# Reordering VectorE's slot tables among the late weight splits, and ScalarE's last exponential ahead of four stores

## Chip, core and metric

The kernel runs on one core of a Trainium2 chip. The metric is the device time of one launch in microseconds. Each median is over a few launches of the same program.

## What is computed

A graph layer and then a mixture of experts, each on layer-normalised rows and each added to its input:

```
x = x + elu((A_hat @ layernorm(x)) @ w)        # 4096 nodes x 256; A_hat = D^-1/2 (adj + I) D^-1/2, adj dense 4096 x 4096
logits = layernorm(x) @ gate_w + gate_b        # 8 experts, top 2, softmax over the two
h = relu(einsum("bsh,ehf->bsef", layernorm(x), w1) + b1)      # w1: 8 x 256 x 512
x = x + sum_e weight_e * (einsum("bsef,efh->bseh", h, w2) + b2)   # w2: 8 x 512 x 256
```

Everything is float32 in accuracy: each operand is split into a high part (rounded to fp32r) and a low part (the rest), and a product is three matmuls.

## The kernel before, in words

There are two blocks with a barrier between them. `graph_layer` (about 506 us of the trace) multiplies the adjacency in 64 blocks of 512 x 512, adds, normalises the rows, picks two experts for each row, and writes three things to DRAM: the normalised rows (`rows`), the sums x2 (`out`), and the notes, an 8-byte record for each pair of row and expert at a place that sorts them by expert. `experts` then runs over 71 slots (`SLOTS`) of 128 rows: it gathers rows by `ids`, applies one expert's two matrices, and scatter-adds into `out` by `dst`. It can't start before `ids`, `dst`, `gates`, `tile_expert` and `due` are in SBUF, which VectorE's `tables()` writes at the very end of `graph_layer`.

The order on each engine is written out by hand, engine by engine, and semaphores join them. The change is in what stands behind the last adjacency product, where four things go on at once:

- **Weights.** Sixteen matrices of 128 x 1024 (`MATRICES`, numbers 0 to 15; 0 to 7 are the `w1` of the eight experts, 8 to 15 their `w2`, the last that of expert 2) are fetched by SP into staging buffers, ScalarE rounds each into its high part (`high_part`, L863) and VectorE subtracts to get its low part (`low_part`, L1217). Numbers 3 to 15 come late. Their staging place follows `STAGED`: 9, 10, 11 and 12 reuse the places of 3 to 6, 13 that of 7, 14 that of 8 and 15 that of 9, so SP fetches 13, 14 and 15 only when the low parts of 7, 8 and 9 are done. `high_part(n)` waits for the fetch, `low_part(n)` for the high part. Number 15 also has to wait (`rows_gone`) for the last `out` stores, since its low part goes where the last sums lay.
- **Stores.** ScalarE itself issues the last two pairs of stores (`store(left)`, `store(right)`, L892 and L893): 256 KB of `rows` and 256 KB of `out` each. All of its later instructions are queued behind these issues.
- **Routing of the last strip.** VectorE: `choose`, then `rank`, then `slots` (where each expert's slots begin), `beside_places(0)` and `(1)` with a few TensorE matmuls behind each (L1434), `loose_rows`, `own_places` (24 one-hot tables, eight triples, which TensorE multiplies as they come, L1441), `owners` (which slot a page belongs to), TensorE (L1446, L1449), `lone_slots_copied`, TensorE (L1453), the last matmuls (L1457) on the notes, `free_rows` and `tables`. `slots` needs ScalarE's last exponential (`weigh(routes[-1])`, L850), which needs the difference that `choose` makes.
- **Notes.** GpSimd sends the notes of the earlier strips with indirect DMAs (L728), waits until they have landed, and loads the whole table back (`paged`, L767). TensorE's L1457 waits for that load.

`AFTER` is a tuple of four groups of late low parts; VectorE makes group 0 behind `choose(routes[-2])`, group 1 behind `order(routes[-2])`, group 2 behind `rank(routes[-1])`, and group 3 amid and behind the tables. SP ends the block only when all stores have landed.

Of the kernel before, what the change touches and what calls it, by code (L numbers as in the profile page):

```python
# [70 lines left out]
LEAVES = (42, 45, 48, 50, 53, 56, 60)  # L71
ROUTES = [(7, 6), (5, 4), (1,), (0,), (3,), (2,)]
BY_POOL = ()
AFTER = ((3,), (4, 5, 6), (7, 8, 9, 10), (11, 12, 13, 14, 15))
STAGES = 6

BIASES = 8
# [23 lines left out]
class Chain:  # L101
# [5 lines left out]
    def step(self, ins):  # L107
        self.n += 1
        ins.then_inc(self.sem, 1)
        self.eng.wait_ge(self.sem, self.n)  # L110
# [238 lines left out]
def graph_layer(nc, ctx, x, adj, adj_rows, w, gate_w, gate_b, b1, b2, const, rows, notes, added_to, consts, at_const, acc,  # L349
                ids, dst, gates, tile_expert, due, raw, weights, spare, b1a, b2a):  # L350
    plan = Plan()
    units, routes, ending = plan.units, plan.routes, plan.ending
# [94 lines left out]
    def lane_hot(n):  # L447
        return eb[:, n // 2, n % 2 * P:(n % 2 + 1) * P]

    def slot_hot(n):  # L450
        at = hots_at + n % SLOT_HOTS * 2 * SLOTS
        return room[:, at:at + 2 * SLOTS].rearrange("p (d q) -> p d q", d=2)
# [92 lines left out]
    def of_unit(ap, unit):  # L545
        return ap[unit.tile * P:(unit.tile + unit.count) * P, :].rearrange("(t p) c -> p t c", p=P)

    def pairs_by(u):

        return sum(v.count for v in units[:u]) // YT  # L550
# [9 lines left out]
    def low_by(n):  # L560

        mine = [k for k in range(n + 1) if MATRICES[k][2] != "high" and (k in BY_POOL) == (n in BY_POOL)]
        return low_by_p if n in BY_POOL else low_by_v, len(mine)
# [11 lines left out]
    def staged(n):  # L575
        where = stage_of(n)[0]
        return where if len(where.shape) == 2 else where.rearrange("p h i -> p (h i)")
# [14 lines left out]
    def rows_gone(eng, n):  # L592

        second, e, _ = MATRICES[n]
        for unit in units if second else ():
            if unit.tile // SUB == e:
                stored = (last_stored[1], 16 * 2) if unit in units[-2:] else (x2_stored[unit.u % 2], 16 * (unit.u // 2 + 1))
                eng.wait_ge(*stored)
                eng.wait_ge(xh_ready, unit.u + 1)

    def parts_free(e):

        return end.n if e // (E // 4) % 2 == 0 else end.n + 1

    def matrix(n):

        second, e, what = MATRICES[n]
        src = (weights.w2 if second else weights.w1)[e]
        parts_of = (weights.w2r, weights.w2l) if second else (weights.w1r, weights.w1l)
        high, low = (v[:, e].rearrange("p k f -> p (k f)") for v in parts_of)  # L610
        return src, passing[:, 1] if what == "low" else high, low
# [158 lines left out]
    def _(act):  # L770
# [68 lines left out]
        def turned_rows(unit):  # L839
            for q in range(unit.count // YT):  # L840
                m = pairs_by(unit.u) + q
                act.wait_ge(xh_turned, m + 1)
                if m >= 2:
                    act.wait_ge(logits_made, m - 1)
                act.activation(xht[:, m % 2, :], ps_x[:, m % 2, :], ACT.Copy).then_inc(xht_ready, 1)

        def weigh(unit):

            act.wait_ge(diff_ready, unit.u + 1)
            act.activation(col[:, 1, 0:unit.count], col[:, 0, 0:unit.count], ACT.Exp).then_inc(exp_ready, 1)  # L850

        def high_part(n):
            _, high, _ = matrix(n)
            second, e, what = MATRICES[n]
            act.wait_ge(weights_loaded[n], 16)
            if what == "low":
                act.wait_ge(*low_by(n - 1))
                act.wait_ge(weights_high, n)
            elif second:
                act.wait_ge(block_done, parts_free(e))  # L860
            else:
                act.wait_ge(block_done, 1 + max(b.n for b in plan.mult if b.j == e))
            act.activation(high, staged(n), ACT.Copy).then_inc(weights_high, 1)  # L863
# [26 lines left out]
        def store(unit):  # L890
            act.wait_ge(xh_ready, unit.u + 1)
            act.dma_start(of_unit(rows, unit), xh[:, unit.u % 2, 0:unit.count, :]).then_inc(last_stored[0], 16)  # L892
            act.dma_start(of_unit(added_to, unit), acc[:, unit.tile:unit.tile + unit.count, :]  # L893
                          ).then_inc(last_stored[1], 16)

        left, right = units[-2:]
        late = iter(range(len(BETWEEN), len(MATRICES)))
# [9 lines left out]
        normalise_rows(right)  # L907
        turned_rows(left)
        turned_rows(right)
        store(left)  # L910
        store(right)
        for n in range(3):
            high_part(next(late))
        weigh(routes[-1])
        for n in late:
            high_part(n)

# [1 line left out]
    def _(dve):  # L919
# [195 lines left out]
        def rank(unit):  # L1115

            n = unit.count
            dve.wait_ge(rank_made, unit.u + 1)
            step(dve.tensor_tensor(lg[:, 0:n, :], ps_rank[:, unit.tile:unit.tile + n, :],
                                   region[:, 0:1, :].broadcast_to([P, n, E]), ALU.add))  # L1120
            step(dve.tensor_tensor(region[:, 0, :], region[:, 0, :], ps_new, ALU.add))
# [33 lines left out]
        def loose_rows():  # L1155

            dve.wait_ge(loose_made, 2)
            dve.tensor_scalar(loose[:, :], ps_loose, consts[:, at_const["row"]], -1.0, ALU.subtract, ALU.add
                              ).then_inc(loose_ready, 1)

        def own_places(unit):

            for k in range(2):
                for t in range(unit.count):
                    n, tile = k * unit.count + t, unit.tile + t
                    lane, slot = spot[:, 0, k, t:t + 1], spot[:, 1, k, t:t + 1]
                    dve.tensor_scalar(lane_hot(n), consts[:, at_const["lane"]], lane, None, ALU.is_equal)
                    if n >= SLOT_HOTS:
                        dve.wait_ge(hots_used, n - SLOT_HOTS + 1)
                    dve.tensor_scalar(slot_hot(n)[:, 0, :], consts[:, at_const["tile"]], slot, number[:, tile:tile + 1],  # L1170
                                      ALU.is_equal, ALU.mult)
                    dve.tensor_scalar(slot_hot(n)[:, 1, :], consts[:, at_const["tile"]], slot, heavy[:, k, t:t + 1],
                                      ALU.is_equal, ALU.mult).then_inc(hots_made, 1)

        def owners():

            pick = room[:, E * NT:E * NT + 6 * E].rearrange("p (c k e) -> p c k e", c=2, k=3)
            dve.wait_ge(loose_turned_made, 1)
            dve.tensor_copy(loose_turned, ps_turned)
            step(dve.tensor_scalar(ex[:, 2, :], ex[:, 2, :], 1.0, None, ALU.is_le))  # L1180
            step(dve.tensor_tensor(pick, page_hot[:, :, :].unsqueeze(2).broadcast_to([P, 2, 3, E]),
                                   ex[:, 0:3, :].unsqueeze(1).broadcast_to([P, 2, 3, E]), ALU.mult))
            step(dve.tensor_reduce(find[:, 0:2, :], pick, AX.X, ALU.add))
            dve.tensor_tensor(lone[:, :, :], page_hot[:, :, :], find[:, 0:2, 2:3].broadcast_to([P, 2, E]), ALU.mult)
            step(dve.tensor_scalar(find[:, 2, 0:2], find[:, 0:2, 0], page_at[:, :], None, ALU.add))
            step(dve.tensor_tensor(find[:, 3, 0:2], find[:, 2, 0:2], find[:, 0:2, 1], ALU.is_ge))
            step(dve.scalar_tensor_tensor(find[:, 2, 0:2], find[:, 3, 0:2], float(P), find[:, 2, 0:2], ALU.mult, ALU.add))
            for k in range(2):
                last = dve.tensor_scalar(owner[:, k, :], consts[:, at_const["tile"]], find[:, 2, k:k + 1], None, ALU.is_equal)
            last.then_inc(owner_ready, 1)  # L1190
# [22 lines left out]
        def low_part(n):  # L1213
            _, high, low = matrix(n)
            dve.wait_ge(weights_high, n + 1)
            rows_gone(dve, n)
            dve.tensor_tensor(low, staged(n), high.bitcast(F32), ALU.subtract).then_inc(low_by_v, 1)  # L1217
# [40 lines left out]
        choose(routes[-2])  # L1258
        for n in AFTER[0]:
            low_part(n)  # L1260
        order(routes[-2])
        for n in AFTER[1]:
            low_part(n)
        choose(routes[-1])
        rank(routes[-1])
        for n in AFTER[2]:
            low_part(n)
        slots(routes[-1])
        beside_places(0)
        for n in AFTER[3][:1]:  # L1270
            low_part(n)
        beside_places(1)
        for n in AFTER[3][1:2]:
            low_part(n)
        loose_rows()
        own_places(routes[-1])
        owners()
        for n in AFTER[3][2:3]:
            low_part(n)
        lone_slots_copied()  # L1280
        for n in AFTER[3][3:]:
            low_part(n)
# [493 lines left out]
```

## Time and profile before

| | us |
|---|---|
| median of 3 runs | 793.74 (792.78 to 794.36) |
| the profiled execution | 791.89 |
| its span in the trace | 790.1 |
| of it `graph_layer` to the barrier | 505.8 |
| PE busy | 719.0 |
| DVE busy | 544.0 |
| ACT busy | 391.2 |
| POOL busy | 306.2 |

The profiled execution took 1.8 us more than the span of its instructions, and 1.85 us less than the median. PE is TensorE, DVE VectorE, ACT ScalarE, POOL GpSimd; q1 is SP's DMA queue, q10 ScalarE's and q0 GpSimd's. Times in the rows are microseconds from the start of the span. A busy share over the whole span says little here: what matters is which wait ends last between the last adjacency product (449 us) and the barrier.

### The profile page before, as it was taken

The page shows a single profiled execution, that of the slowest core. Times are in us where ns is not written, and L with a number is a line of the kernel's source. Part 1 is how long each engine was busy: PE and PEld are TensorE (multiplying, and loading weights), DVE is VectorE, ACT ScalarE, POOL GpSimd, SP SyncE. Part 2 cuts the span into 40 slices and gives each one's busy share as a digit, 9 for nine tenths or more (in the row PEclk, how much of TensorE's full clock was granted, in tenths as well). Part 3 has the DMA queues.
Part 4 walks back from the last instruction along what each step waited for, and adds up shares of the span by engine and source line. Part 5 has one row for each costly group of instructions (what it writes and reads, how often), then busy time and mean ns, then how long its engine had stood idle before and what let it go on. Part 6 is the DMA issues. An engine that isn't in the chain of part 4 may idle for free. (4 is left out here: it accounts for less than half of the span.)

```text
span 790.1 us, 16311 instructions
## 1 busy us (share of the span) xinstructions
PE 719.0 (91%) x5475; PEld 680.8 (86%) x5476; DVE 544.0 (69%) x1082; ACT 391.2 (50%) x549; POOL 306.2 (39%) x413
## 2 busy tenths in 40 slices
PE   6999999999999999999999830699999999999993
PEld 6999999999999999999999820478888888888883
DVE  4778886876777657867776775556766766767662
ACT  5969766446455635776546443023333334334331
POOL 4000000000000000325588771237687777877863
PEclk9999999999999999999999955589999999999998
DMA  9999998657875748776887699114444444444432
GB/s 324 400 415 419 416 417 342 223 214 277 324 255 178 260 186 328 264 263 228 228 171 168 166 267 202 33 36 76 73 67 77 69 67 73 74 68 75 71 58 34
DMA packets 52520, 155.80 MB, mean 197 GB/s; under 512 B 7056, under 2 KB 32784, under 8 KB 39920
## 3 DMA queue, kind: packets, MB, share of 16 engines
q1 hardware_dynamic: 35776, 134.79, 49.1%
q0 software_dynamic: 15600, 19.21, 15.0%
q10 hardware_dynamic: 1088, 1.05, 0.5%
q8 instruction: 36, 0.59, 0.3%
q14 instruction: 20, 0.16, 0.1%
HBM read 137.01 MB, written 18.01 MB: 196 GB/s over the span
## 5 line engine op out<-in xcount | busy, mean ns | idle before, releaser
L1327 PE MATMUL ps_prod<-w1r,w2r 128*128 128x256 f32 x1472 | 270.1, 284 | 1.9 <-DVE w1l L997 1.7
L1327 PEld LDWEIGHTS ps_prod<-w1r,w2r 128*128 128x128 f32 x1472 | 231.1, 192 | 2.3 <-DVE w2r L972 2.1
L1327 PE MATMUL ps_prod<-w1l,w2r 128*128 128x256 f32 x736 | 208.2, 283 | 0.0
L972 DVE TENSOR_TENSOR w2r<-raw,w2r 128x2048 fp32r<-128x2048 f32 x53 | 121.4, 2290 | 78.1 <-ACT w2r L795 78.1
L795 ACT ACTIVATE w2r<-raw 128x2048 fp32r<-128x2048 f32 x53 | 101.5, 1914 | 123.9 <-PE ps_prod L1327 80.8
L1327 PEld LDWEIGHTS ps_prod<-w1l,w2r 128*128 128x128 f32 x736 | 141.2, 192 | 0.0
L1585 POOL DMA_INDIRECT out<-yo,dst x71 | 112.8, 1588 | 37.6 <-ACT yo L1614 31.0
L1327 PE MATMUL ps_x<-w1r,w2r 128*128 128x256 f32 x576 | 105.7, 284 | 2.4 <-DVE w1l L997 1.6
L1609 ACT ACTIVATE hr<-ps_ht 128x512 fp32r<-128x512 f32 x71 | 42.4, 597 | 117.9 <-PE ps_ht L1700 117.9
L1327 PEld LDWEIGHTS ps_x<-w1r,w2r 128*128 128x128 f32 x576 | 90.5, 192 | 2.7 <-issue 1.8
L1628 DVE TENSOR_TENSOR h<-ps_h,b1a 128x512 f32<-128x512 f32 x71 | 77.7, 1095 | 20.5 <-PE ps_h L1669 20.1
L1692 PE MATMUL ps_o<-w2r,hr 128*128 x284 | 85.9, 302 | 3.7 <-issue 2.1
L1570 POOL DMA_INDIRECT xg<-rows,ids x71 | 70.6, 995 | 39.8 <-issue 20.8
L1327 PE MATMUL ps_x<-w1l,w2r 128*128 128x256 f32 x288 | 81.5, 283 | 0.0
L1692 PE MATMUL ps_o<-w2l,hr 128*128 x284 | 80.4, 283 | 0.0
L1692 PE MATMUL ps_o<-w2r,hl 128*128 x284 | 80.2, 282 | 0.0
L728 POOL DMA_INDIRECT notes<-note,place x56 | 70.0, 1249 | 22.1 <-issue 16.5
L1648 DVE SCALAR_TENSOR_TENSOR hl<-ps_ht,hr 128x512 fp32r<-128x512 f32 x71 | 49.1, 691 | 38.8 <-ACT hr L1609 38.8
L738 POOL TENSOR_TENSOR rp<-rp 128x4 f32<-128x4 f32 x18 | 5.3, 296 | 163.1 <-DVE rp L1051 162.1
L1669 PE MATMUL ps_h<-w1r,xgr 128*128 x142 | 62.9, 443 | 3.3 <-issue 2.3
L753 POOL MEMSET eb<- 128x256 f32 x1 | 0.3, 312 | 169.0 <-DVE w1l L997 169.0
L1692 PEld LDWEIGHTS ps_o<-w2r,hr 128*128 128x128 f32 x284 | 53.8, 190 | 11.2 <-issue 6.1
(217 smaller groups left out, 1354.5 us busy)
## 6 DMA issues: line engine op xcount, KB each, us to landing
raw<-adj_in SPq DMA_DIRECT2D x53, 1024.0 KB, 8.4
raw<-adj_rows_in SPq DMA_DIRECT2D x20, 1024.0 KB, 11.2
spare_r<-adj_rows_in SPq DMA_DIRECT2D x9, 1024.0 KB, 8.6
spare_l<-adj_in SPq DMA_DIRECT2D x7, 1024.0 KB, 9.5
spare_l<-adj_rows_in SPq DMA_DIRECT2D x6, 1024.0 KB, 13.0
ring_end<-w_in SPq DMA_DIRECT2D x9, 512.0 KB, 12.4
acc<-x_in SPq DMA_DIRECT2D x8, 512.0 KB, 11.8
spare_r<-adj_in SPq DMA_DIRECT2D x4, 1024.0 KB, 11.0
```

Source lines behind the costliest of these rows:

```text
L728: pool.indirect_dma_start(notes, bass.IndirectOffsetOnAxis(ap=to, axis=0), note[:, route.u % NOTES, k, n, :], None).then_inc(notes_sent[ro ...
L738: step(pool.tensor_tensor(tmp, r, r, ALU.mult))
L795: act.activation(ar[:, b.n % 2, :, :], ring(b.slot), ACT.Copy).then_inc(a_high, 1)
L972: dve.tensor_tensor(al[:, b.n % 2, :, :], ring(b.slot), ar[:, b.n % 2, :, :].bitcast(F32), ALU.subtract).then_inc(a_low, 1)
L1327: last = pe.matmul(halves[b.group.half][:, i, :], lhs, rhs, start=(b.first and sub == 0 and i % 2 == 0 and q == 0), stop=(b.closes and sub ...
L1570: pool.indirect_dma_start(xg[:, q % RG, :], None, rows, bass.IndirectOffsetOnAxis(ap=ids[:, q:q + 1].bitcast(U32), axis=0)).then_inc(xg_lo ...
L1585: pool.indirect_dma_start(out, bass.IndirectOffsetOnAxis(ap=dst[:, q:q + 1].bitcast(U32), axis=0), yo[:, q % 2, :], None, compute_op=ALU.a ...
L1609: act.activation(hr[:, k, :], ps_ht[:, k, :], ACT.Relu).then_inc(h_high, 1)
L1628: dve.tensor_tensor(h.rearrange("p (c f) -> p f c", c=KF), ps_h[:, k, :].rearrange("p (f c) -> p f c", c=KF), b1a[:, bass.ds(e, 1), :].rea ...
L1648: dve.scalar_tensor_tensor(hl[:, k, :], ps_ht[:, k, :], 0.0, hr[:, k, :].bitcast(F32), ALU.max, ALU.subtract).then_inc(h_low, 1)
L1669: last = pe.matmul(ps_h[:, k, :], lhs, rhs, start=(c == 0 and n == 0), stop=(c == KC - 1 and n == 2))
L1692: last = pe.matmul(ps_o[:, 1 - k, 0:C], lhs, rhs, start=(c == 0 and n == 0), stop=(c == KF - 1 and n == 2))
```

## The change

On VectorE, group 2 of the low parts is cut from four matrices to two, so `slots`, and all that follows, come two low parts earlier. The seven low parts of group 3 are dealt out otherwise: none between the `beside_places`, one ahead of `own_places`, one ahead of `owners`, one ahead of `lone_slots_copied`, and four behind it. On ScalarE, the high parts of 7 and 8 and the last exponential stand ahead of the four stores; before, three high parts and the exponential stood behind them. No instruction is added or removed.

```diff
-AFTER = ((3,), (4, 5, 6), (7, 8, 9, 10), (11, 12, 13, 14, 15))
+AFTER = ((3,), (4, 5, 6), (7, 8), (9, 10, 11, 12, 13, 14, 15))
@@ scalar
         turned_rows(left)
         turned_rows(right)
+        for n in AFTER[2]:
+            high_part(next(late))
+        weigh(routes[-1])
         store(left)
         store(right)
-        for n in range(3):
-            high_part(next(late))
-        weigh(routes[-1])
         for n in late:
             high_part(n)
@@ vector
         slots(routes[-1])
         beside_places(0)
-        for n in AFTER[3][:1]:
-            low_part(n)
         beside_places(1)
-        for n in AFTER[3][1:2]:
-            low_part(n)
         loose_rows()
+        low_part(AFTER[3][0])
         own_places(routes[-1])
+        low_part(AFTER[3][1])
         owners()
-        for n in AFTER[3][2:3]:
-            low_part(n)
+        low_part(AFTER[3][2])
         lone_slots_copied()
         for n in AFTER[3][3:]:
             low_part(n)
```

VectorE around `beside_places`, as the difference of its instruction order (a minus is a row of before, a plus one of the change; `w2l` is a low part, `xe<-consts,beside` is `beside_places`, L1158 is `loose_rows`, L1167 and L1170 begin `own_places`):

```order
 L1145 RECIPROCAL heavy<-col 128x4
 L1146 TENSOR_TENSOR heavy<-heavy,col 128x4
-L1152 TENSOR_TENSOR xe<-consts,beside 128x1024
+L1152 TENSOR_TENSOR xe<-consts,beside 128x1024 x2
+L1158 TENSOR_SCALAR consts<-ps_y,consts 128x8
 L1217 TENSOR_TENSOR w2l<-ring_end,w2r 128x1024
-L1152 TENSOR_TENSOR xe<-consts,beside 128x1024
-L1217 TENSOR_TENSOR w2l<-ring_end,w2r 128x1024
-L1158 TENSOR_SCALAR consts<-ps_y,consts 128x8
 L1167 TENSOR_SCALAR eb<-consts,spot 128x128
 L1170 TENSOR_SCALAR xe<-consts,spot,number 128x71
```

The two low parts that stood between and behind the `beside_places` (numbers 11 and 12) are gone from there, and one (number 9) stands between `loose_rows` and `own_places`.

VectorE at the end of `owners` (L1187 and L1189) and at `lone_slots_copied` (L1195), up to `free_rows` (L1201):

```order
 L1187 SCALAR_TENSOR_TENSOR find<-find 128x2
 L1189 TENSOR_SCALAR xe<-consts,find 128x71 x2
-L1217 TENSOR_TENSOR w2l<-sum_v,w2r 128x1024
+L1217 TENSOR_TENSOR w2l<-ring_end,w2r 128x1024
 L1195 COPY xe<-ps_y 8x71
-L1217 TENSOR_TENSOR w2l<-sum_v,w2r 128x1024
+L1217 TENSOR_TENSOR w2l<-ring_end,w2r 128x1024
+L1217 TENSOR_TENSOR w2l<-sum_v,w2r 128x1024 x2
 L1217 TENSOR_TENSOR w2l<-ring_end,w2r 128x1024
 L1201 TENSOR_SCALAR consts<-ps_x,number 128x71
```

Four low parts (12 to 15) stand now between `lone_slots_copied` and `free_rows`, where two (14 and 15) stood.

ScalarE around the stores (L863 is a high part, L850 the exponential, L892 and L893 the issues of the stores; L845 the last copies of turned rows):

```order
 L845 ACTIVATE sum_v<-ps_x 128x512 x2
+L863 ACTIVATE w1r<-sum_v 128x1024
+L863 ACTIVATE w2r<-sum_v 128x1024
+L850 ACTIVATE col<-col 128x4
 L892 DMA rows<-xh 128x2x256
 L893 DMA out<-acc 128x2x256
 L892 DMA rows<-xh 128x2x256
 L893 DMA out<-acc 128x2x256
-L863 ACTIVATE w1r<-sum_v 128x1024
-L863 ACTIVATE w2r<-sum_v 128x1024
-L863 ACTIVATE w2r<-ring_end 128x1024
-L850 ACTIVATE col<-col 128x4
```

The exponential stood behind three high parts and four issues, the third of which (number 9) waits for a fetch; now it stands ahead of the issues.

## Rows read from the trace of the kernel before

**Rows 1.** Timeline of VectorE (start us, busy us, engine, line, operation, releaser of the idle time).
```profile
469.25 0.16 DVE L1121 TENSOR_TENSOR region<-region,ps_y 128x8 f32<-128x8 f32 x1
...
479.18 1.23 DVE L1217 TENSOR_TENSOR w2l<-ring_end,w2r 128x1024 fp32r<-128x1024 f32 x1 [5.54 <-ACT w2r L863]
...
484.20 0.16 DVE L1129 TENSOR_TENSOR ex<-region 128x8 f32<-128x8 f32 x1
...
487.88 1.22 DVE L1152 TENSOR_TENSOR xe<-consts,beside 128x1024 bf16<-128x1024 f32 x1
...
492.43 0.22 DVE L1158 TENSOR_SCALAR consts<-ps_y,consts 128x8 f32<-128x8 f32 x1
492.57 0.28 DVE L1167 TENSOR_SCALAR eb<-consts,spot 128x128 f32<-128x128 f32 x1
...
497.75 0.27 DVE L1179 COPY xe<-ps_y 8x128 f32<-8x128 f32 x1
...
499.69 1.22 DVE L1217 TENSOR_TENSOR w2l<-sum_v,w2r 128x1024 fp32r<-128x1024 f32 x1
501.45 0.22 DVE L1195 COPY xe<-ps_y 8x71 f32<-8x71 f32 x1 [0.54 <-PE ps_y L1449]
501.60 1.20 DVE L1217 TENSOR_TENSOR w2l<-sum_v,w2r 128x1024 fp32r<-128x1024 f32 x1
502.73 1.21 DVE L1217 TENSOR_TENSOR w2l<-ring_end,w2r 128x1024 fp32r<-128x1024 f32 x1
...
504.44 0.23 DVE L1206 TENSOR_SCALAR ids<-ps_x 128x71 int32<-128x71 f32 x1 [0.31 <-PE ps_x L1457]
```

**Rows 2.** Timeline of ScalarE and its DMA queue (ACTq), same columns.
```profile
463.47 0.40 ACTq L892 DMA_DIRECT2D rows<-xh  x1
...
468.71 1.27 ACTq L893 DMA_DIRECT2D out<-acc  x1
470.09 1.06 ACT L863 ACTIVATE w1r<-sum_v 128x1024 fp32r<-128x1024 f32 x1 [6.03 <-issue]
...
478.09 1.06 ACT L863 ACTIVATE w2r<-ring_end 128x1024 fp32r<-128x1024 f32 x1 [6.00 <-DMA ring_end<-w_in]
...
492.86 1.06 ACT L863 ACTIVATE w2r<-ring_end 128x1024 fp32r<-128x1024 f32 x1 [0.67 <-DMA ring_end<-w_in]
```

**Rows 3.** Timeline of TensorE, same columns.
```profile
489.16 0.37 PE L1434 MATMUL ps_y<-counted,xe 128*128 128x1 bf16 x8 [20.17 <-DVE xe L1152]
...
502.36 1.98 PE L1457 MATMUL ps_x<-xe 128*128 128x71 f32 x8
```

**Rows 4.** Timeline of GpSimd, same columns.
```profile
441.07 2.96 POOL L728 DMA_INDIRECT notes<-note,place  x1 [0.30 <-issue]
...
476.20 0.97 POOL L728 DMA_INDIRECT notes<-note,place  x1 [0.30 <-issue]
489.07 0.79 POOL L767 DMA_DIRECT2D xe<-notes  x1 [11.90 <-issue]
```

**Rows 5.** DMA queues of 470 to 492 us: packets, MB, share of 16 engines.
```profile
q1 hardware_dynamic: 1029, 3.79, 74.3%
q10 hardware_dynamic: 1083, 1.05, 18.9%
...
xe<-notes POOLq DMA_DIRECT2D x1, 256.0 KB, 4.2
```

**Rows 6.** ScalarE's queue and issues, 463 to 470 us (count, KB each, us to landing).
```profile
q10 hardware_dynamic: 2, 0.00, 0.1%
...
out<-acc ACTq DMA_DIRECT2D x2, 256.0 KB, 23.4
```

**Rows 7.** GpSimd's DMA issue of 476 to 489 us, same columns.
```profile
notes<-note,place POOLq DMA_INDIRECT x1, 12.3
```

**Rows 8.** Windows of TensorE: busy us (instructions), granted clock, DMA share, GB/s.
```profile
516.00:520.00 4.00, 4.00 (x15) 0.50 0.11 33
520.00:524.00 4.00, 4.00 (x28) 0.95 0.00 0
```

## Prediction

> **What bounds the kernel now.** I read the stretch between the last adjacency product and the barrier (449 to 505.8 us) engine by engine in the timelines, then the DMA queues of the same stretch. VectorE closes the block: its tables start at 504.44 [rows 1], and the barrier follows 1.32 us later, at 505.76. Backwards from there it has hardly any idle time until 484.20, where `slots` starts. Ahead of `slots` it waited 5.54 us for the high part of matrix 9 [rows 1], which waited 6.00 us for its fetch [rows 2], and then again for number 10. So `slots` stood behind two low parts that hang on DMA. Its own inputs were there long before: the rank was done at 469.41 (469.25 + 0.16) [rows 1], and the exponential needs only what `choose` gives. TensorE had nothing at all for 20.17 us until the first `beside_places` table came [rows 3]. The DMA queues are what runs meanwhile: from 470 to 492 us q1 (SP's fetches) takes 74.3% of the 16 engines and q10 (the four stores) 18.9% [rows 5]. The last fetch lands at 492.8, since the high part of 15 starts at 492.86 behind a wait for it [rows 2]; the read-back of the notes is issued at 489.07 [rows 4] and lands 4.2 us later [rows 5], at 493.3. The block goes on for 12.5 us after that with work of VectorE and TensorE alone, and little of that work depends on what landed last.
>
> **The change, step by step.** The work is the same, so the question is how early each piece can stand. Starts in the changed kernel:
>
> Rank ends at 469.41. The low parts of 7 and 8 follow at once, because their high parts no longer stand behind the stores (the first of them started at 470.09 after 6.03 us of store issues, [rows 2]; now it can start those 6.03 earlier). One low part costs 1.13 (501.60 to 502.73) [rows 1]; two end at 471.7. The exponential is ready by 468.9, ahead of `slots`.
>
> `slots`: 484.20 to 487.88 is 3.68 [rows 1], so `beside_places(0)` at 475.4. Its TensorE matmuls start 1.28 later and take 0.37 (489.16 against 487.88) [rows 1, 3], 1.65 and a hand-over of 0.05. This round was half covered by low part 11; now VectorE waits it out, about 0.5 twice: second table at 477.1, `loose_rows` at 478.8. It takes 0.14 (492.43 to 492.57) [rows 1]. Then low part 9, whose high part ended at 479.15 (478.09 + 1.06) [rows 2]: 478.94 by VectorE, 479.18 by the fetch. The two meet, so this low part is where it was [rows 1], and with it the fetch of 15 that it releases. From here all is VectorE's own work.
>
> `own_places` starts at 480.3 and takes 5.18 (492.57 to 497.75) [rows 1]: 485.5. Low part 10: 486.6. `owners`, 1.94 (497.75 to 499.69) [rows 1]: 488.6. Low part 11 follows; the high parts of 10 to 14 stand between the last two rows of ScalarE [rows 2], and where they end now, each is done 0.6 us or more before I need it. From the end of `owners` to `lone_slots_copied` TensorE sets 1.76 (499.69 to 501.45) [rows 1], so 490.3, and 0.15 more. Low parts 12 to 15 at 490.5, 491.6, 492.8 and 493.9; the high part of 15 ends at 493.92 (492.86 + 1.06) [rows 2], so the last is on time within 0.05. It started at 502.73 before: 8.8 us earlier.
>
> TensorE's last matmuls took 1.98 from 502.36 [rows 3]. They can start at 493.3, when the notes have landed: 9.0 earlier. They end at 495.3, and VectorE's `free_rows` at 495.4. Tables at 495.4 against 504.44, barrier at 496.7 against 505.76: 9.0.
>
> So three things meet within half a microsecond: VectorE's chain, the fetch of 15, the notes. All three have to be on time, and a landing of 4.2 us may well differ by a fraction of itself, so I take 0.6 off; that is a choice and no row. **Gain 8.4.** The stage of experts behind the barrier is unchanged and moves as a whole.
>
> Costed at nothing: the stores. Their issues move from 463.47 to 468.9, behind the exponential, 5.4 us later. The issues cost ScalarE 6.5 us (463.47 to 469.98) [rows 2], so they end at about 475.4; the cover is the wait for the fetch of 9, which ends at 478.09 [rows 2]: 2.7 to spare. If it is used up, low part 9 and all behind it slip one for one. The bytes are not dearer later: q10 moved 2 packets before 470 [rows 6], so the stores issued from 463.5 on really ran from 470 to 492 [rows 5]. The queues are full in that time (74.3 and 18.9 are 93% of it), so what q10 does not take early q1 takes, and all together ends at the same 492 to 493. It matters, since low part 15 waits for the last store.
>
> **A rule against it.** From 470 to 492 us q1 moved 1029 packets and q10 1083 [rows 5]: one for one, though q1's are nearly four times as large. The last two `out` stores took 23.4 us from issue to landing [rows 6]. The Trainium skill ("DMA: Bandwidth & Descriptors", section "Queues, rings and completion order") says that each DMA engine takes turns between the queues that have work, a packet at a time. By that rule the trace agrees, and a store of so many small packets can't be hurried while SP's queue is full; this is the first rival. By the row alone, with q1 empty near the end, the rest of q10 goes at once: the sum stays 8.4.
>
> **The rivals.**
>
> *Stores land late.* The last store is issued 5.4 later, at 474.1 (468.71 + 5.4), and takes its 23.4 again [rows 2, 6]: 497.5. Low part 15 starts there and not at 493.9: 3.6 later, gain 9.0 - 3.6 = 5.4. Against it: q1's packets run out by 492, and what is left of q10 (18.9% of 22 us is 4.2 us for all 1083 packets) then takes at most 1 to 2 us. Time 786.5 by the profiled execution, 788.3 as a median. Chance 0.15.
>
> *Notes land late.* The send at 441.07 took 2.96, where the usual is 0.97 [rows 4], and a subtraction of VectorE ran beside it. VectorE now runs `slots` and both `beside_places` during the last sends, where it idled. One or two sends longer by 2.0 each move the read-back, and TensorE's last matmuls with it: gain 9.0 - 2.0 = 7.0, or 5.0 for two. In the Trainium skill ("SBUF — State Buffer", section "SBUF: two separate sides") this is a lock: an instruction of VectorE with two SBUF inputs can hold the port pair that it shares with GpSimd for its whole length. By that rule the first `beside_places`, 1.22 long, would hold up one send. For it: that row; against it: the sends beside the low parts of 7 and 8 were not lengthened. The last send needs 12.3 to land [rows 7], which is what GpSimd's 11.90 of waiting [rows 4] is. 784.9 to 786.9 profiled, 786.7 to 788.7 as a median. Chance 0.12.
>
> *The clock.* The granted clock is 0.50 (1.2 GHz) through the whole stretch and still in the window that ends at 520, and 0.95 in the next [rows 8], so that it rises to full (2.4 GHz) at about 520.4, 14.6 us behind the barrier. At 0.50 a 4 us window holds 15 instructions, in the next it holds 28 [rows 8], so each us of low clock loses 13/28 = 0.46. If the clock rises at the same absolute time as before, 9 us later relative to the barrier, 4.2 are lost: gain 4.8, 787.1 profiled, 788.9 as a median. Chance 0.1. If it rises right at the barrier, up to 14.6 x 0.46 = 6.7 more is gained: chance 0.05 for any large part of it.
>
> *Slower.* The same mechanism farther out: TensorE now has its one-hot matmuls at 480 to 486, then gaps, then 5 us of nothing around the barrier. If that kept the clock low for longer than 9.0 / 0.46 = 20 us beyond its old distance of 14.6, the kernel would be slower; for 25 us it would be 2.5 slower, 796.2 as a median. Nothing in the trace shows such a thing: the clock rose after TensorE had been busy without a gap for the whole window ahead (4.00 of 4.00) [rows 8]. Chance 0.03.
>
> *No change.* Fetches 9 to 15 come later by as much as VectorE gains, or the ScalarE issues last past 478 by 9. They would have to take 15.5 and not 6.5, with q1 no fuller than before. Chance 0.05: 793.7.
>
> **Numbers.** Forecast case (gain 7.2 to 9.8): chance 0.5. By the profiled execution 791.89 - 8.4 = 783.5; that execution stood 1.85 under the median of 793.74, so the median should be 785.3. The range goes from 783.0 (the forecast's 9.8, and 1 for a slight help by the clock) to 789.2 (the clock rival, with 0.3 of spread); it leaves out the last two cases and the tails, 0.15 to 0.2. A measurement of this kernel tells 0.2%, 1.6 us, from no change. Faster than that 0.91, within 0.05, slower 0.04.
>
> **What would show it.** Right: `slots` at about 471.7 on VectorE and no wait of 5.54 ahead of low part 9; the first L1434 on TensorE at 476.7; stores issued at 468.9; low part 15 at 494 with its releaser the high part; L1457 at 493.3; barrier at 496.7; full clock at about 511.4. Wrong: low part 15 released by a store, or the read-back issued after 490 (a rival each), the high part of 9 started behind the issues, or full clock later than 514.

## The result, and the profile after

| | median, us | ratio to before |
|---|---|---|
| before | 794.05 (792.78 to 794.92, 4 runs) | |
| changed | 784.69 (782.48 to 788.12, 4 runs) | 0.9863, 95% interval 0.983 to 0.9897 |
| changed, second set, own runs of before | 784.44 against 791.34 | 0.9902, 0.9865 to 0.9938 |
| changed, third set, another chip | 801.97 against 810.28 | 0.9896, 0.9856 to 0.9936 |

The change makes the kernel faster: by 1.0 to 1.4% in the ratios, and by 9.4, 6.9 and 8.3 us in the medians of the three sets. The profiled execution took 782.48 us, 9.41 less than that of before, with a span of 780.7.

A thing to watch in all that follows: the last adjacency product ends at a slightly different time in each trace (the rank ends at 469.41 before, at 470.35 here), so places are best counted from the end of the rank. "Fetch 9" is short for the fetch of matrix 9, and the "chain" of VectorE is its row of instructions from the rank to the tables. VectorE after the change (same columns as in [rows 1]; its own functions keep their line numbers, TensorE's are three lower than before):

```profile
470.19 0.16 DVE L1121 TENSOR_TENSOR region<-region,ps_y 128x8 f32<-128x8 f32 x1
470.38 1.22 DVE L1217 TENSOR_TENSOR w1l<-sum_v,w1r 128x1024 fp32r<-128x1024 f32 x1
...
472.66 0.16 DVE L1129 TENSOR_TENSOR ex<-region 128x8 f32<-128x8 f32 x1
...
476.67 1.22 DVE L1152 TENSOR_TENSOR xe<-consts,beside 128x1024 bf16<-128x1024 f32 x1
478.36 1.23 DVE L1152 TENSOR_TENSOR xe<-consts,beside 128x1024 bf16<-128x1024 f32 x1 [0.47 <-PE ps_y L1431]
480.06 0.23 DVE L1158 TENSOR_SCALAR consts<-ps_y,consts 128x8 f32<-128x8 f32 x1 [0.47 <-PE ps_y L1431]
480.89 1.23 DVE L1217 TENSOR_TENSOR w2l<-ring_end,w2r 128x1024 fp32r<-128x1024 f32 x1 [0.61 <-ACT w2r L863]
482.04 0.28 DVE L1167 TENSOR_SCALAR eb<-consts,spot 128x128 f32<-128x128 f32 x1
...
488.36 0.27 DVE L1179 COPY xe<-ps_y 8x128 f32<-8x128 f32 x1
...
492.05 0.22 DVE L1195 COPY xe<-ps_y 8x71 f32<-8x71 f32 x1 [0.54 <-PE ps_y L1446]
...
495.61 1.21 DVE L1217 TENSOR_TENSOR w2l<-ring_end,w2r 128x1024 fp32r<-128x1024 f32 x1
...
497.05 0.23 DVE L1206 TENSOR_SCALAR ids<-ps_x 128x71 int32<-128x71 f32 x1
```

Where [rows 1] has the wait of 5.54 ahead of low part 9, and `slots` behind it at 484.20, `slots` now starts at 472.66, 2.3 us behind the rank. The two waits of 0.47 at the beside tables are new, and the wait ahead of low part 9 is 0.61. The tables start at 497.05.

ScalarE and its queue (ACTq), against [rows 2]: the high parts of 7 and 8 start at 464.88, the exponential stands at 469.60 ahead of the four issues, and the next high part waits for fetch 9 and not for the issues.

```profile
464.88 1.05 ACT L863 ACTIVATE w1r<-sum_v 128x1024 fp32r<-128x1024 f32 x1
...
469.60 0.21 ACT L850 ACTIVATE col<-col 128x4 f32<-128x4 f32 x1 [2.72 <-DVE col L1087]
469.60 0.40 ACTq L892 DMA_DIRECT2D rows<-xh  x1
...
472.31 1.42 ACTq L893 DMA_DIRECT2D out<-acc  x1
479.81 1.06 ACT L863 ACTIVATE w2r<-ring_end 128x1024 fp32r<-128x1024 f32 x1 [10.00 <-DMA ring_end<-w_in]
...
493.35 1.06 ACT L863 ACTIVATE w2r<-ring_end 128x1024 fp32r<-128x1024 f32 x1 [0.50 <-DMA ring_end<-w_in]
```

TensorE (against [rows 3]) has its first beside matmuls at 477.95, and its last ones wait for the read-back of the notes:

```profile
477.95 0.38 PE L1431 MATMUL ps_y<-counted,xe 128*128 128x1 bf16 x8 [8.03 <-DVE xe L1152]
...
494.88 1.98 PE L1454 MATMUL ps_x<-xe 128*128 128x71 f32 x8 [1.85 <-DMA xe<-notes]
```

GpSimd (against [rows 4]): one send beside VectorE's low part 7 took 1.67, the last stands at 477.83, the read-back at 490.91.

```profile
470.77 1.67 POOL L728 DMA_INDIRECT notes<-note,place  x1 [0.30 <-issue]
...
477.83 0.97 POOL L728 DMA_INDIRECT notes<-note,place  x1 [0.31 <-issue]
490.91 0.79 POOL L767 DMA_DIRECT2D xe<-notes  x1 [12.11 <-issue]
```

The DMA queues from 470 to 492 us (packets, MB, share; then issues with KB and us to landing; against [rows 5] and [rows 6]):

```profile
q1 hardware_dynamic: 1030, 3.83, 83.5%
q10 hardware_dynamic: 908, 0.88, 16.2%
...
out<-acc ACTq DMA_DIRECT2D x2, 256.0 KB, 21.5
```

TensorE's windows at the rise of the granted clock (busy us, instructions, clock, DMA share, GB/s; against [rows 8]):

```profile
504.00:508.00 4.00, 3.18 (x10) 0.55 0.27 70
508.00:512.00 4.00, 4.00 (x29) 1.00 0.11 33
```

The difference of the two profiled executions comes out as a sum. From the end of the rank to the barrier: 505.76 - 469.41 = 36.35 before, 498.36 - 470.35 = 28.01 after, 8.34 gained. The adjacency stage ended 0.94 later, which the change can't have done: it stands behind that stage, and with the same program the rank ended at 469.45 in e0. The experts' stage took 284.3 before and 282.3 after, 2.0 gained. 8.34 - 0.94 + 2.0 = 9.4, which is the measured 9.41.

### The profile page after: what moved, and what is told of

It reads as the page before. It is cut to its first block and busy times, and to the rows that moved or that the text cites. A ratio compares the mean times of both kernels' runs of the same rounds, so it can differ in the third digit from the quotient of the medians.

```text
span 780.7 us, 16311 instructions
## 1 busy us (share of the span) xinstructions
PE 720.8 (92%) x5475; PEld 682.5 (87%) x5476; DVE 544.4 (70%) x1082; ACT 391.4 (50%) x549; POOL 306.9 (39%) x413
## 5 line engine op out<-in xcount | busy, mean ns | idle before, releaser
L1582 POOL DMA_INDIRECT out<-yo,dst x71 | 112.8, 1588 | 34.1 <-ACT yo L1611 27.5
L1625 DVE TENSOR_TENSOR h<-ps_h,b1a 128x512 f32<-128x512 f32 x71 | 77.8, 1096 | 19.3 <-PE ps_h L1666 18.8
## 6 DMA issues: line engine op xcount, KB each, us to landing
raw<-adj_rows_in SPq DMA_DIRECT2D x20, 1024.0 KB, 11.4
spare_r<-adj_in SPq DMA_DIRECT2D x4, 1024.0 KB, 11.4
```

The costliest lines, as they stand in the source:

```text
L1582: pool.indirect_dma_start(out, bass.IndirectOffsetOnAxis(ap=dst[:, q:q + 1].bitcast(U32), axis=0), yo[:, q % 2, :], None, compute_op=ALU.a ...
L1625: dve.tensor_tensor(h.rearrange("p (c f) -> p f c", c=KF), ps_h[:, k, :].rearrange("p (f c) -> p f c", c=KF), b1a[:, bass.ds(e, 1), :].rea ...
```

## The experiments

The first set, with both kernels, stands above. e0 to e3 ran on one chip, e4 to e6 on another and e7 and e8 on a third, each with its own runs of the kernel before, and the changed kernel itself did not run beside e4 to e6. So a ratio of one chip is set against a ratio of another only roughly.

All places are counted from the end of the rank; "gather" is the first gather of the experts' stage, 0.7 us behind the barrier. "Stage" is from there to the end of the span, "rise" the time from the gather to full granted clock.

| kernel | fetch 9 used | tables | gather | stage | rise |
|---|---|---|---|---|---|
| before | 8.7 | 35.0 | 37.0 | 283.7 | 14.0 |
| changed | 9.5 | 26.7 | 28.7 | 281.7 | 8.5 |
| e0, changed again | 5.2 | 25.7 | 27.7 | 283.9 | 13.0 |
| e1, VectorE's part alone | 8.0 | 29.6 | 31.6 | 282.2 | 8.5 |
| e2, ScalarE's part alone | 5.2 | 31.2 | 33.2 | 284.1 | 13.9 |
| e3, stores first | 6.2 | 25.7 | 27.7 | 284.4 | 13.4 |
| e4, stores behind fetch 9 | 9.9 | 27.1 | 29.1 | 282.1 | 7.3 |
| e5, TensorE kept busy | 9.5 | 27.6 | 29.6 | 281.8 | 7.6 |
| e6, stores left out | 8.3 | 25.7 | 27.7 | 283.8 | 12.4 |
| e7, tables first (other chip) | 12.1 | 25.7 | 27.7 | 284.4 | 13.8 |
| e8, changed, third look (other chip) | 11.2 | 28.5 | 30.6 | 284.0 | 13.1 |

"Fetch 9 used" is the start of the high part that waits for it.

### e0: the changed kernel again

> The changed kernel again, for a closer interval and a second trace. In its first trace the barrier came 7.4 us earlier than before, and 8.3 us earlier when both are counted from the end of the rank, and the experts' stage behind the barrier was 2.0 us shorter, its clock having risen 9.4 us behind the barrier and not 14.6. Theory 1 (the reordering gives 8.3, the clock's share is chance): barrier 28 us behind the end of the rank again (27.5 to 28.8), the stage behind it anywhere from 281.5 to 285, median of times 8 to 10 us under the kernel before, and scattered more than before. Theory 2 (the new order itself brings the clock up sooner): the stage is 282.3 again within 0.3 and the clock again rises 9 to 10 us behind the barrier.

Time 784.44 against 791.34, ratio 0.9902 (0.9865 to 0.9938). The rank ended at 469.45 and the tables came 25.7 us behind it; in this execution fetch 9 was used at 5.2 and no wait for it was left.

```profile
474.60 1.06 ACT L863 ACTIVATE w2r<-ring_end 128x1024 fp32r<-128x1024 f32 x1 [5.69 <-DMA ring_end<-w_in]
```

The barrier came at 27.0, half a us sooner than theory 1 had it, and the medians differ by 6.9 us where it had 8 to 10. The clock rose 13.0 behind the gather and the stage took 283.9, as before the change. So theory 2 is out and theory 1 holds in the main: the 2.0 us that the stage gave in the first trace are not the order's, since the same program showed both.

Why fetch 9 was so much later in the first trace is seen only in part. There SP's queue moved 30 packets, 0.11 MB, in the 3 us from 471.35 to 474.35; in e0, in the same 3 us counted from the rank, it moved 272 packets, 1.04 MB. GpSimd's queue moved 8 and 89. Both went slow together for some us in the first trace, and what made them slow stays open.

### e1: VectorE's part alone

```diff
-        for n in AFTER[2]:
-            high_part(next(late))
-        weigh(routes[-1])
         store(left)
         store(right)
+        for n in range(3):
+            high_part(next(late))
+        weigh(routes[-1])
```

> VectorE's new order, ScalarE's old one: stores, three high parts, then the exponential. Theory 1 (the exponential is needed amid slots): slots starts at 473.5 in the times of the trace of before, stops ahead of its last three instructions until the exponential at 479.3, which stands behind high part 9; the beside tables come at 479.9, the chain behind them has the same lengths, the tables are written 4.9 us earlier than before and not 9.0. About half the gain, 4 to 6 us by the barrier. Theory 2 (the place of the exponential is worth nothing, the gain is VectorE's order): 8 to 9 us by the barrier.

Time 788.27 against 791.34, ratio 0.9954 (0.9928 to 0.998). VectorE starts `slots` at 473.71 and stops ahead of its last three instructions:

```profile
473.71 0.16 DVE L1129 TENSOR_TENSOR ex<-region 128x8 f32<-128x8 f32 x1
...
476.66 0.17 DVE L1142 SCALAR_TENSOR_TENSOR spot<-spot 128x8 f32<-128x8 f32 x1
480.07 0.17 DVE L1144 TENSOR_SCALAR col<-col 128x4 f32<-128x4 f32 x1 [3.24 <-ACT col L850]
```

The 3.24 us are the wait for the exponential, which stands behind high part 9. Theory 1: 5.4 us are gained by the gather (37.0 to 31.6), where the whole change gives 8.3 and 9.3, and in the medians 3.1 where it gives 6.9 on the same chip.

### e2: ScalarE's part alone

The kernel before, with the two high parts and the exponential ahead of the stores as in the change.

> ScalarE's new order (two high parts and the exponential ahead of the stores), VectorE's old one. Theory 1 (VectorE waits for fetches 9 and 10 ahead of slots whatever ScalarE does): low parts 7 and 8 are 1.8 us earlier, the wait ahead of low part 9 grows from 5.5 to about 7, slots stays where it was, barrier within 0.7 of before, 0 us plus or minus 1. Theory 2 (later stores let the fetches through sooner): fetches 9 and 10 land 1 to 3 us earlier and the gain is as much.

Time 790.49 against 791.34, ratio 0.9983 (0.9957 to 1.0008): by the times no difference. In the trace VectorE still has its two waits ahead of `slots`:

```profile
477.22 1.23 DVE L1217 TENSOR_TENSOR w2l<-ring_end,w2r 128x1024 fp32r<-128x1024 f32 x1 [3.92 <-ACT w2r L863]
480.69 1.23 DVE L1217 TENSOR_TENSOR w2l<-ring_end,w2r 128x1024 fp32r<-128x1024 f32 x1 [2.25 <-ACT w2r L863]
481.83 0.16 DVE L1129 TENSOR_TENSOR ex<-region 128x8 f32<-128x8 f32 x1
```

The trace itself shows the gather 3.9 us sooner than before, so theory 1 missed there (it had the wait ahead of low part 9 grow to 7, and it was 3.92), and theory 2 had 1 to 3: the fetches came 3.5 us sooner than in the trace of before. But e0 and the first trace of the change, one program, differ by 4.3 us in that same landing (5.2 and 9.5), so one trace can't make it the work of the order, and the times don't. Whether ScalarE's part alone gives 1 us stays open.

### e3: the stores first, as they were

```diff
+        store(left)
+        store(right)
         for n in AFTER[2]:
             high_part(next(late))
         weigh(routes[-1])
-        store(left)
-        store(right)
```

> The changed kernel, but the four stores are issued ahead of high parts 7 and 8 and the exponential, as they were in the kernel before. Theory 1 (the store issues only hold ScalarE for 6 us): high part 7 ends at 471.2, low part 7 starts 1.8 us later than in the changed kernel, and of this 1.5 are left at the barrier: gain 1.5 us less than the changed kernel's. Theory 2 (stores sooner are stores landed sooner, and the last low part waits for them): nothing lost, or up to 1 us won. Theory 3 (the stores are served in step with the fetches, so sooner stores delay the fetch of 9): the high part of 9 is later than in the changed kernel.

Time 785.54 against 791.34, ratio 0.9905 (0.9873 to 0.9936): not told apart from the changed kernel (0.9902), and the tables at 25.7 as in e0. ScalarE's queue:

```profile
466.30 0.40 ACTq L892 DMA_DIRECT2D rows<-xh  x1
...
469.68 0.76 ACTq L893 DMA_DIRECT2D out<-acc  x1
470.55 1.06 ACT L863 ACTIVATE w1r<-sum_v 128x1024 fp32r<-128x1024 f32 x1 [3.66 <-issue]
...
472.45 0.19 ACT L850 ACTIVATE col<-col 128x4 f32<-128x4 f32 x1
```

The four issues took 4.1 us here, not 6.5, and the rank ended at 472.25, 5.95 behind the first issue. High part 7 was done at 471.61, ahead of the rank, so the low parts of 7 and 8 waited for nothing, and the exponential at 472.45 was done before `slots` began at 474.57. Theory 1 had a loss that needs issues of 6.5 us; with 4.1 there is none. Theory 3 isn't borne out: fetch 9 was used at 6.2, between the 5.2 and 9.5 of the changed kernel. e1 and e3 differ only in the place of high part 9 and the exponential. So what counts in ScalarE's part is that the exponential stands ahead of the wait for fetch 9; that it stands ahead of the stores is worth nothing that these times show.

### e4: the stores behind fetch 9

```diff
         weigh(routes[-1])
+        high_part(next(late))
         store(left)
         store(right)
```

> The changed kernel, but the four stores stand one place further back, behind high part 9, so that ScalarE issues them only when fetch 9 has landed (475 to 480 us in the traces so far). Theory 1 (stores alone catch up when SP's queue has run dry, so their place hardly matters up to some point): the last store lands at 496 to 498, low part 15 waits up to 3 us for it, barrier 29 to 31 us behind the end of the rank where the changed kernel had 27.7 and 28.7. Theory 2 (stores go in step with the fetches the whole way, 22 us for their 1083 packets): landed at about 504, barrier 36 us behind the rank, all of the gain lost.

Time 783.54 against 794.51, ratio 0.9879 (0.9827 to 0.9931). The stores were issued 16 us later than in the kernel before, and took half as long to land (issues of 463 to 502 us in the second fence: KB and us to landing):

```profile
479.64 0.40 ACTq L892 DMA_DIRECT2D rows<-xh  x1
...
481.53 0.51 ACTq L893 DMA_DIRECT2D out<-acc  x1
```

```profile
rows<-xh ACTq DMA_DIRECT2D x2, 256.0 KB, 11.4
out<-acc ACTq DMA_DIRECT2D x2, 256.0 KB, 12.0
```

11.4 and 12.0 us where it was 23.4 [rows 6]. SP, which waits for them, was through 3.5 us before the barrier, 24.9 behind the rank; in the changed kernel it was through 24.2 behind it. No low part waited for a store. This is theory 1, and better than it: it had the last store at 496 to 498 and the barrier at 29 to 31 behind the rank, and the barrier came at 28.4. In these traces, stores that share the engines with a full queue take as long as that queue lasts, and stores issued late catch up when it runs dry: from 489.78 to 490.78 q10 moved 285 packets here, and q1 28. The tables come 1.4 us later than in e0, which is the wait of 1.33 for the high part of 9, whose fetch landed late in this trace.

### e5: TensorE kept busy around the barrier

```diff
+        pe.wait_ge(weights_high, 8)
+        pe.wait_ge(acc_added, len(plan.groups) + 1)
+        busy(4)
         pe.wait_ge(owner_ready, 1)
...
+        busy(2)
         pe.wait_ge(notes_loaded, 16)
...
         last.then_inc(slots_made, 1)
+        busy(2)
...
+        for _ in range(7):
+            pe.matmul(ps_o[:, 0, :], weights.w1r[:, 0, 0, 0:P], weights.w1r[:, 0, 0, :], start=True, stop=True,
+                      skip_group_check=True)
```

Here `busy(n)` is n matmuls of 128 x 512 of `w1r` into `ps_prod`, and the last lines stand at the start of the experts' block.

> The changed kernel with matmuls of no use (fp32r, 128 x 512) in TensorE's waits: four ahead of the owners' matmuls, two ahead of the last ones, two behind them, and seven at the start of the experts' block, ahead of the first gathered rows. So far the granted clock rose 8.5 us behind the first gather in two traces (stage of experts 281.7 and 282.2) and 13.0 to 14.0 behind it in four (283.7 to 284.4). Theory 1 (TensorE's gaps around the barrier hold the clock down): it rises within 5 us of the first gather, the stage takes 279.5 to 281.5, and the time is 2 to 3 us under the changed kernel. Theory 2 (the rise has other causes): 8.5 or 13.5 again, 281.7 or 284, the time unchanged or up to 0.5 longer.

Time 786.47 against 794.51, ratio 0.9892 (0.9844 to 0.994): no better than the ratios of the changed kernel (0.9863 to 0.9902). The windows show something that no other trace has:

```profile
484.00:488.00 4.00, 4.00 (x14) 0.50 1.10 209
488.00:492.00 4.00, 3.20 (x18) 0.65 0.97 251
492.00:496.00 4.00, 1.10 (x4) 0.77 0.51 171
496.00:500.00 4.00, 3.29 (x11) 0.50 0.00 0
...
504.00:508.00 4.00, 3.28 (x8) 0.52 0.32 98
508.00:512.00 4.00, 3.14 (x21) 1.00 0.11 33
```

With 4.00 and 3.20 us of work in two windows the clock had already risen to full ahead of the barrier, and by the mean of 0.77 of the next window it fell again at about 494, in TensorE's wait of 3.00 us for the notes (493.2 to 496.2). It then rose 7.6 us behind the gather, no sooner than in e4 (7.3), which has no added matmuls. The stage took 281.8, over theory 1's 281.5 and at theory 2's 281.7, so theory 1 is not borne out. What decides between a rise near 8 and one near 13.5 stays open. TensorE's work behind the gather doesn't: in the four windows of 1 us from 5 to 9 behind it, e1 has 1.00, 1.00, 0.86 and 0.33 us of work and rose at 8.5, and e8 has 1.00, 1.00, 0.90 and 0.28 and rose at 13.1.

This is also the one trace of the new order in which the notes set the end. Their read-back was issued 21.1 behind the rank, the last matmuls started at 496.18, and VectorE waited 1.50 for them ahead of the tables.

### e6: the stores left out

The four stores are gone from ScalarE's end and stand at the start of the kernel, which delays all that follows: the rank ends at 485.59.

> The changed kernel with the four late stores left out; the same four go out at the very start with rows of x in them (so the last strip's rows of the output are not the reference's), which delays the start by some us. Only what lies between the end of the rank and the barrier counts. Theory 1 (VectorE's own chain of 25.7 us from the rank to the tables is what is left, the stores take about 4 us of the DMA engines): the last fetch lands 3 to 4 us sooner behind the rank, the barrier only 0 to 0.5 sooner than in the better of the two traces of the changed kernel (27.7). Theory 2 (DMA still bounds this stretch): the barrier comes 2 us sooner or more, 25.5 or less.

There is one execution, and its time as a whole says nothing here. VectorE's low part 9 and the tables:

```profile
495.12 1.21 DVE L1221 TENSOR_TENSOR w2l<-ring_end,w2r 128x1024 fp32r<-128x1024 f32 x1
...
511.26 0.23 DVE L1210 TENSOR_SCALAR ids<-ps_x 128x71 int32<-128x71 f32 x1
```

The tables start 25.7 us behind the rank and the gather comes at 27.7: the same as e0 and e3 to a tenth, with no store in the stretch at all. The fetches were not sooner (the high part of 15 starts 21.6 behind the rank, in e0 20.7), so that part of theory 1 missed. Its main part holds: the order leaves a chain of VectorE of 25.7 us, and DMA only adds to it where a landing is late. Fetch 9 was used at 8.3, early enough to cost nothing.

### e7 and e8: the low parts where they wait for nothing, and a third look

```diff
-        for n in AFTER[2]:
-            low_part(n)
         slots(routes[-1])
         beside_places(0)
+        low_part(AFTER[2][0])
         beside_places(1)
+        low_part(AFTER[2][1])
         loose_rows()
-        low_part(AFTER[3][0])
         own_places(routes[-1])
+        low_part(AFTER[3][0])
         low_part(AFTER[3][1])
         owners()
```

> The changed kernel with VectorE's low parts where they fill its own waits and hang on no fetch: slots at once behind the rank, low part 7 between the two beside tables, 8 ahead of the loose rows, 9 and 10 behind the one-hot tables and not ahead of and amid them. Theory 1 (VectorE's chain binds, with 0.94 of waiting in it, and low part 9 holds it up where its fetch is late): no wait at the beside tables and none for high part 9; the tables come 24.8 us behind the rank where they came 25.7 and 26.7, if fetch 15 and the notes allow; barrier 26.7 to 28.5 behind the rank, time 0 to 1.5 us under the changed kernel. Theory 2 (fetch 15, released up to 6 us later, takes the place of the wait): the high part of 15 starts 3 us or more later behind the rank than in the changed kernel (20.7 and 23.0) and the barrier comes no sooner.

> The changed kernel for the third time, on the chip of the run above, for a third trace and a closer interval. Barrier 27.5 to 29 behind the rank; the time 6 to 10 us under the kernel before; the stage of experts near 281.8 or near 283.9, by when the clock rises.

Both ran on another chip, on which the kernel before takes 810.28. There the changed kernel gave 801.97 (ratio 0.9896) and e7 798.55 (ratio 0.985, 0.9811 to 0.9889). In e8 VectorE waits 2.70 for fetch 9, used at 11.2, and everything stands behind. The barrier came 29.9 behind the rank, over the expected 27.5 to 29; the stage and the time came as expected:

```profile
489.33 0.23 DVE L1158 TENSOR_SCALAR consts<-ps_y,consts 128x8 f32<-128x8 f32 x1 [0.47 <-PE ps_y L1431]
492.25 1.23 DVE L1217 TENSOR_TENSOR w2l<-ring_end,w2r 128x1024 fp32r<-128x1024 f32 x1 [2.70 <-ACT w2r L863]
```

In e7 fetch 9 was used later still (12.1) and cost nothing, since the one-hot tables were done first and low part 9 then found its high part ready. The waits at the beside tables are gone, and two others are new, 0.63 ahead of low part 10 and 0.25 ahead of low part 15:

```profile
502.33 1.23 DVE L1217 TENSOR_TENSOR w2l<-ring_end,w2r 128x1024 fp32r<-128x1024 f32 x1 [0.63 <-ACT w2r L863]
...
511.05 1.23 DVE L1217 TENSOR_TENSOR w2l<-ring_end,w2r 128x1024 fp32r<-128x1024 f32 x1 [0.25 <-ACT w2r L863]
```

The gather came 27.7 behind the rank against 30.6. The chain was not shorter than 25.7, and theory 1 had hoped for 24.8: the two waits of 0.47 that it saved came back as these two. Theory 2 had the high part of 15 at least 3 us later; it started at 23.1, and in e8 at 23.3. e7 has the lower median, but the intervals of 0.985 and 0.9896 overlap, so a gain over the changed kernel isn't shown by the times. The two traces show a stretch 2.9 us shorter, with fetch 9 late in both; where it was early (e0) the changed kernel needs the same 27.7. And the profiled execution of e7 is the longer of the two as a whole (800.7 against 796.33), because its rank ended at 486.85 and not at 479.94.

## Why the prediction was right, and where it was off

Forecast 785.3 with 783.0 to 789.2, measured 784.69. The path it named is the path that e1, e3 and the traces show: VectorE's order with the exponential ahead of fetch 9. That the first trace's total comes so near is in part luck: its 9.4 are 8.34 from this path, 2.0 from the clock, which the forecast had as unchanged, and 0.94 lost ahead of the stretch. Point by point, from the end of the rank:

- **`slots` no longer behind fetches 9 and 10.** Forecast 2.3, measured 2.3. Shown also by e1, where the exponential puts a wait in its place, and e2, where VectorE's old order keeps the old one.
- **The beside tables and the new waits.** Forecast 0.5 twice, measured 0.47 twice. `slots` took 4.01 and not 3.68: one small instruction of it took 0.42. In the other traces it took 3.7 where it had no wait in it.
- **Low part 9 where it was.** Forecast 9.8, measured 10.5. The fetch was used at 9.5. I took its landing for fixed; over eleven traces it lies between 5.2 and 12.1. That is the term that was too small: only the 0.6 stood for it, and e8 shows a price of 2.7.
- **`own_places`, `owners`, the lone slots, the low parts behind them.** As forecast within 0.1 each. Low part 15 at 25.3 for 24.5, late by what low part 9 was late.
- **Fetch 15.** Forecast to meet VectorE within 0.05; its high part ended at 494.41 and low part 15 began at 495.61, so it had 1.2 to spare.
- **The last matmuls.** Forecast 23.9 with the notes, measured 24.5; both ends met within 0.2, as written: TensorE was done at 496.86, and VectorE's tables started at 497.05.
- **The 0.6 taken off as a choice** came out as the lateness of this trace: 8.34 gained for 8.4 forecast. But it was no row, and the cost is 0 in one trace and 2.7 in another: e0, where nothing was late, gained 9.35.
- **Stores at no cost.** Right (e4, e6). The rival of late stores (0.15) is refuted: SP had all stores 3.8 us before the barrier, and e4's, issued 10 us later still, were through 0.7 us later behind the rank. My reason, that q1 runs dry and q10 catches up, is shown by the queues of the changed kernel from 490 to 492 us, in part:

```profile
q1 hardware_dynamic: 102, 0.36, 43.7%
q10 hardware_dynamic: 262, 0.25, 35.5%
```

  262 packets against 102, where the kernel before had 155 against 89 in the same 2 us and went one for one over the whole 22 [rows 5]. By the Trainium skill ("DMA: Bandwidth & Descriptors", "Queues, rings and completion order") the engines take turns between queues with work; the trace agrees in both halves, the step-by-step one and the end. But the issues were costed at 6.5 us as if fixed; they took 4.1 behind the exponential (469.60 to 473.73) and 2.4 in e4.
- **Notes late.** In this trace one send took 1.67 for 0.97, beside low part 7 and not beside `beside_places`; the read-back stood 20.6 behind the rank for 19.7. It was issued at 490.91, past the 490 that the prediction named as a sign of this rival, and the delay was hidden behind VectorE's. In e0 the rival's mechanism is there in full:

```profile
475.46 1.23 DVE L1152 TENSOR_TENSOR xe<-consts,beside 128x1024 bf16<-128x1024 f32 x1
475.68 1.85 POOL L728 DMA_INDIRECT notes<-note,place  x1 [0.30 <-issue]
477.83 1.39 POOL L728 DMA_INDIRECT notes<-note,place  x1 [0.30 <-issue]
```

  With the 1.67 of an earlier one, the sends of e0 are 2.0 us longer than at 0.97 each, and yet the read-back came sooner, at 18.8. The same three sends are long in e3 and e4 (read-backs at 19.1 and 18.4) and in e5 (21.1, where it cost 0.9 of the tables' place). So the rival had the sends right and the step behind them wrong: when the read-back goes out hangs more on how long the last notes take to land (GpSimd waited 12.11 here and 9.05 in e0) than on the sends.
- **The clock.** Here a step failed: I had the stage move as a whole, with rises at the same distance as the forecast, and rivals in which the clock costs. It rose 8.5 behind the gather and gave 2.0; the only case of a sooner rise was one "right at the barrier", with a chance of 0.05. e0 and e8, the same program, and e3, e6 and e7 show about the old distance (12.4 to 13.8), so it is no effect of the change. A reading was off too: the granted clock was not 0.50 through the whole stretch but 1.00 from 449 to 454 and 0.50 only from 456 on, which the sums don't use. The price used, 0.46 per us at low clock, is high by a quarter: 14.0 less 8.5 is 5.5, times 0.46 is 2.5, measured 2.0.

## What to carry over

When an engine waits for transfers with its own ready work queued behind the wait, put the ready work first, and look on every other engine for the one small input of that work (here a 0.2 us exponential) that stands behind the same wait: without it the reorder gives about half. A landing that fits within a tenth in one trace may differ by 4 to 6 us in the next of the same program (fetch 9 was used at 9.5, 5.2 and 11.2), so work that hangs on it belongs behind all that doesn't, not just where one trace has it arrive. Count stages from a common event, and take a stage's clock apart from the edit's effect.

## What was not expected of the hardware

- After the first of the four stores was issued, its queue moved no packet for 3 to 7 us: the first ones came at 469.5 to 470 for an issue at 463.47, at 476 to 476.5 for 469.60, and at 483 to 483.5 for 479.64. In the last of these SP's queue ran at its usual rate meanwhile (279 packets, 1.01 MB, from 479.64 to 483); in the first it went slow itself (36 packets, 0.20 MB, from 467 to 471), so that a part of the silence is not ScalarE's queue's own.
- The rise of the granted clock to 2.4 GHz has two places in eleven traces: 7.3 to 8.5 us behind the first gather (four traces, stages of 281.7 to 282.2) and 12.4 to 14.0 (seven, 283.7 to 284.4), for one program too.
- The chip of e7 and e8 is slower by more than any edit here gives: the kernel before had medians of 794.05, 791.34 and 794.51 us in the other sets and 810.28 on this one, where the ratio of the change (0.9896) was much as in the second set (0.9902). In the two traces the experts' stage is as long as elsewhere (284.4 and 284.0); the time is lost ahead of the rank, which ended at 486.85 and 479.94.
